# Attention's values matmuls in two bursts of four key tiles, every second step, instead of four of two

## The chip, the cores and the metric

One Trainium2 chip, one of its cores. The metric is device time of one execution in microseconds (us). The engines are TensorE (PE; its weight loads are listed apart, as PEld), VectorE (DVE), ScalarE (ACT), GpSimd (POOL) and SyncE (SP), which issues most DMAs.

## What is computed

```python
x = layernorm(x + einsum('nm,bmd->bnd', adj, x) @ W0 + b0)          # x: 8 x 1024 x 256
q, k, v = x @ Wq + bq, x @ Wk + bk, x @ Wv + bv                     # 8 heads of 32
scores = einsum('bqhd,bkhd->bhqk', q, k) / sqrt(32) + (1 - adj) * -1e9
x = layernorm(x + (softmax(scores) @ v) @ Wo + bo)
```

The first line is layer_norm_1, which the change doesn't touch. The other three are layer_norm_2. All of it is float32; the projections and the scores split their operands into a high and a low part and sum three products, so that they run in the faster fp32r form.

## The kernel before, in words

layer_norm_2 runs 8 batches one after the other (a loop over seven, the last written out). A batch has 16 **sets**: a set is one tile of 128 queries with one group of four heads (HG = 4). A set is four **steps**, one per head, so a batch has 64 steps (STEPS) and two more in which the last ones end. Each engine has its own list of work in order, written by hand: `attention` of each engine runs the same loop over the step number i, with lags that say how far behind the scores the other stages run. Step i does on TensorE, in this order:

- `score(i)` (L1021): two matmuls of 96 rows by 512 columns give 128 queries by 1024 keys in two PSUM banks, one of two slots. It waits until ScalarE has exponentiated step i-2, which used the same slot.
- `project`, second half, and below its first half (L990): three matmuls each for the output projection of one query tile. They stand in the second half of a batch only, in steps 0 and 3 modulo 4.
- `turn(i-2)` (L1048): eight transposes of the probabilities of two steps ago, four key tiles (the even half) into one PSUM bank and four (the odd half) into the next. ScalarE copies the even half to probsT (L772, `take_even`), VectorE the odd half (L868, `take_odd`).
- `turn_recip` (L1055), in steps 1 modulo 4: one transpose of the four heads' reciprocals.
- `attend(s, part)` (L1069): values times probabilities for the set before last. For each key tile there is one matmul per head, with 32 columns of weights, so that four heads lie side by side in the 128 columns. The output of a set gathers in PSUM bank 7 (O_BANK) over all eight key tiles. The profile counts two matmuls for each one of the program here, since float32 runs in two passes.

VectorE does in its round of step i: the output of a set (L881 and L882, two multiplications by the reciprocals, in rounds 2 modulo 4), the mask of step i (L855, a sum with the mask and a minimum in one), the residual of a projection (L889, rounds 0), the reciprocals (L873, rounds 0), the odd copy of step i-2 (L868), the layer norm's statistics (L833, rounds 2). ScalarE does the even copy of step i-2 (L772), the exponential of step i (L779, with the sum read out behind it) and, in rounds 1, the copy of the turned reciprocals (L786). GpSimd widens the reciprocals and makes the low part of the output.

Transposes, reciprocals and projections share a **ring** of three PSUM banks: each entry waits until the entry three before it has been copied out (`wait_ring`). In a set the entries are even and odd of steps 0 to 3 and the reciprocals, which come behind the odd half that is turned in step 1. So in step 2 the even half waits for the even half turned in step 1, and the odd half for the odd half turned in step 1.

`attend` of part 0 waits for the output of the set before (o_ready), as bank 7 is used again, and for both copies of the set's four heads (even_taken, odd_taken); the last part signals av_done, for which the output and the copies of the set after next wait. The lags put part 0 of a set in steps 2 modulo 4 (AV_LAG = 6), then 3, 0 and 1. The last set of a batch stands behind the loop, two parts at once, the projection of tile 6 between them.

Of the kernel before, what the change touches and what calls it, by code (L numbers as in the profile page):

```python
# [458 lines left out]
def layer_norm_2(nc, sb, sem, x1_dram, out, shared, sizes):  # L459
    B, N, D, NT, DC, HALVES, TPH, HD, HG, GROUPS = sizes  # L460
# [6 lines left out]
    SETS = GROUPS * NT  # L467
    PARTS = 3
    T_LAG = 2
    R_LAG = HG - 1 + T_LAG  # L470
    AV_LAG = R_LAG + 1
    O_LAG = AV_LAG + HG
    W_LAG = O_LAG + 1
    S_LAG = W_LAG + 3
# [3 lines left out]
    with ExitStack() as ctx:  # L478
# [72 lines left out]
        def probsT_of(g):  # L551

            return probsT[:, g % 2, :].rearrange("p (h k q) -> p h k q", h=HG, k=NT)
# [16 lines left out]
        def ring_bank(kind, n):  # L570
            return RING_BANK + ring.index((kind, n)) % RING
# [6 lines left out]
        def taken_before(bank, f):  # L578

            return max(n for n in range(f) if qk_banks[n] == bank) + 1  # L580
# [19 lines left out]
        def wait_placed(engine, head, batches):  # L600

            by_pool = sum(PARTS for hd, which in pool_copies if hd == head)
            for semaphore, copies in ((parts_placed[head], 2 * PARTS - by_pool), (placed_by_pool[head], by_pool)):
                if copies:
                    engine.wait_ge(semaphore, 16 * copies * batches)
# [12 lines left out]
        def at(b, per, n):  # L618

            assert n > 0  # L620
            return b * per + n
# [187 lines left out]
        def _(dve):  # L809
# [40 lines left out]
            def attention(b, last):  # L850
# [24 lines left out]
                def output(s):  # L875

                    dve.wait_ge(recipT_ready, at(b, SETS, s + 1))
                    if s >= 1:
                        dve.wait_ge(o_lo_ready, at(b, SETS, s))
                    dve.wait_ge(av_done, at(b, SETS, s + 1))  # L880
                    dve.tensor_tensor(o_full[:], psum[:, O_BANK, 0:P], recipT[:, s % 2], ALU.mult)  # L881
                    dve.tensor_tensor(outputT(s // NT, s % NT)[0], psum[:, O_BANK, 0:P], recipT[:, s % 2], ALU.mult) \  # L882
                       .then_inc(o_ready, 1)
# [8 lines left out]
                for i in range(STEPS + T_LAG):  # L892
                    if i >= O_LAG and (i - O_LAG) % HG == 0:
                        output((i - O_LAG) // HG)
                    if i < STEPS:
# [55 lines left out]
        def _(pe):  # L951
# [58 lines left out]
            def attention(b, last):  # L1010
                def score(i):
                    s, hh = divmod(i, HG)
                    head, qt = HG * (s // NT) + hh, s % NT
                    if i % (HG * NT) < HG:
                        wait_placed(pe, head, b + 1)
                    if i < 2:
                        pe.wait_ge(v_ready, at(b, VF, 2 * i + 2))
                    else:
                        pe.wait_ge(probs_ready, at(b, STEPS, i - 1))
                    for half in range(HALVES):  # L1020
                        ins = pe.matmul(psum[:, 2 * (i % 2) + half, :], q_parts[0:PARTS * HD, head, qt * P:(qt + 1) * P],  # L1021
                                        k_parts[0:PARTS * HD, head, half * BANK:(half + 1) * BANK], start=True, stop=True)
                    ins.then_inc(scores_done, 1)

                def wait_ring(kind, n):

                    position = ring.index((kind, n))
                    if position < RING:

                        pe.wait_ge(qk_lo_ready, at(b, QF, taken_before(RING_BANK + position, QF)))  # L1030
                        return
                    kind, n = ring[position - RING]
                    if kind == "even":
                        pe.wait_ge(even_taken, at(b, STEPS, n + 1))
                    elif kind == "odd":
                        pe.wait_ge(odd_taken, at(b, STEPS, n + 1))
                    elif kind == "recip":
                        pe.wait_ge(recipT_ready, at(b, SETS, n + 1))
                    else:
                        pe.wait_ge(h_ready, at(b, NT, n + 1))  # L1040

                def turn(i):
                    pe.wait_ge(probs_ready, at(b, STEPS, i + 1))
                    for half, kind in enumerate(("even", "odd")):
                        wait_ring(kind, i)
                        for t in range(TPH):
                            kt = half * TPH + t
                            ins = pe.transpose(psum[:, ring_bank(kind, i), t * P:(t + 1) * P],  # L1048
                                               probs[:, i % 2, kt * P:(kt + 1) * P], ident[:])
                        ins.then_inc(turned, 1)  # L1050

                def turn_recip(s):
                    pe.wait_ge(wide_ready, at(b, SETS, s + 1))
                    wait_ring("recip", s)
                    pe.transpose(psum[:, ring_bank("recip", s), 0:P],  # L1055
                                 recip_wide[:].rearrange("p h d -> p (h d)"),
                                 ident[:]).then_inc(recip_turned, 1)

                def attend(s, part):
                    if part == 0:  # L1060
                        if s >= 1:
                            pe.wait_ge(o_ready, at(b, SETS, s))
                        pe.wait_ge(even_taken, at(b, STEPS, HG * (s + 1)))
                        pe.wait_ge(odd_taken, at(b, STEPS, HG * (s + 1)))
                    tiles = range(NT)[part * NT // HG:(part + 1) * NT // HG]
                    for kt in tiles:
                        for hh in range(HG):
                            head = HG * (s // NT) + hh
                            ins = pe.matmul(psum[hh * HD:(hh + 1) * HD, O_BANK, 0:P],  # L1069
                                            v[:, kt, head * HD:(head + 1) * HD], probsT_of(s)[:, hh, kt, :],  # L1070
                                            start=(kt == 0), stop=(kt == NT - 1))
                    if part == HG - 1:
                        ins.then_inc(av_done, 1)

                def project(t, chunks=range(DC)):
                    if chunks[0] == 0:
                        wait_ring("proj", t)
                    if chunks[-1] == DC - 1:
                        pe.wait_ge(o_lo_ready, at(b, SETS, SETS - NT + t + 1))
                    ins = rows_by_weight(ring_bank("proj", t), slice(0, D), lambda g: outputT(g, t), WO, chunks)  # L1080
                    if chunks[-1] == DC - 1:
                        ins.then_inc(proj_done, 1)

                for i in range(STEPS + T_LAG):
                    if i < STEPS:
                        score(i)
                    for f in late.get(i, ()):
                        project_qk(b, f)
                    if i > W_LAG + HG * (SETS - NT) and (i - W_LAG - 1) % HG == 0:
                        project((i - W_LAG - 1) // HG - (SETS - NT), range(DC // 2, DC))  # L1090
                    if i >= T_LAG:
                        turn(i - T_LAG)
                    if i >= R_LAG and (i - R_LAG) % HG == 0:
                        turn_recip((i - R_LAG) // HG)
                    if i >= W_LAG + HG * (SETS - NT) and (i - W_LAG) % HG == 0:
                        project((i - W_LAG) // HG - (SETS - NT), range(0, DC // 2))
                    if i >= AV_LAG:
                        attend((i - AV_LAG) // HG, (i - AV_LAG) % HG)
                    if i >= STEPS and not last:
                        turn_x1(b + 1, i - STEPS)  # L1100

                attend(SETS - 1, 0)
                attend(SETS - 1, 1)
                project(NT - 2)
                attend(SETS - 1, 2)
                attend(SETS - 1, 3)
                if not last:
                    turn_x1(b + 1, 2)
                    turn_x1(b + 1, 3)
                    project_qk(b + 1, 0, b)  # L1110
                    project_qk(b + 1, 1, b)
                project(NT - 1)
                if not last:
                    rest_of_front(b + 1, b)
# [6 lines left out]
            with pe.Fori(0, B - 1) as b:  # L1121
                attention(b, False)
            attention(B - 1, True)


# [21 lines left out]
```

## Time and profile before

| | |
|---|---|
| median of 3 runs | 1618.47 us (1617.93 to 1619.49) |
| the profiled execution, first to last instruction (its span; no other time is given for it) | 1617.2 us |
| PE busy | 1543.8 us, 95% of the span |
| PEld busy | 1229.9 us, 76% |
| DVE busy | 1256.5 us, 78% |
| ACT busy | 1049.3 us, 65% |
| POOL busy | 296.8 us, 18% |
| mean granted clock of TensorE | 0.984 |

How to read it: a busy share is a mean over stages with different limits, and a matmul's row lasts longer than the time to the next matmul, since matmuls are pipelined. What counts on TensorE is the distance from one start to the next. A "[idle before <- who]" at a row's end is the time for which the engine had nothing to do just before, and what ended it; "issue" means that nothing in the profile was waited for.

### The profile page before, as it was taken

To read this page: it belongs to the slowest core of one execution; us is meant where nothing else is said; L and a number is where in the kernel's file an instruction comes from. 1 tells how busy PE (TensorE), PEld (TensorE's weight loads), DVE (VectorE), ACT (ScalarE), POOL (GpSimd) and SP (SyncE) were. 2 spreads that over 40 slices of the span, in tenths; PEclk is the share of its full clock that TensorE was granted. 3 is DMA by queue.
4 is the path that set the end of the run, shared out by engine and by line. 5 is a ranking of instruction groups with operands and counts; after the bars stand their busy time and mean duration, and the time that the engine had idled before them with its cause. 6 is when DMAs were issued, how large, how long until landed. Compare 5 with 4: busy or idle time off the path is not lost.

```text
span 1617.2 us, 42825 instructions
## 1 busy us (share of the span) xinstructions
PE 1543.8 (95%) x15936; PEld 1229.9 (76%) x15936; DVE 1256.5 (78%) x2548; ACT 1049.3 (65%) x1880; POOL 296.8 (18%) x429
## 2 busy tenths in 40 slices
PE   8999996999989999999899989999999999999996
PEld 7888885777867787777677777777777777777775
DVE  5543344998779887998699869996998699968996
ACT  4222112887578766876688758875887588757874
POOL 6223321110211012200220022002210210021001
PEclk9999998999999999999999999999999999999999
DMA  5113135400170008000710063004400350025000
GB/s 198 53 56 101 52 104 130 106 2 2 45 193 2 2 5 231 4 2 2 179 59 2 2 152 86 2 2 124 114 2 2 91 147 2 2 61 149 2 2 28
DMA packets 64717, 101.14 MB, mean 63 GB/s; under 512 B 7536, under 2 KB 50160, under 8 KB 64496
## 3 DMA queue, kind: packets, MB, share of 16 engines
q1 hardware_dynamic: 61040, 88.76, 20.2%
q0 software_dynamic: 3456, 9.44, 2.4%
q8 instruction: 137, 2.24, 0.6%
q14 instruction: 84, 0.69, 0.1%
HBM read 31.07 MB, written 16.78 MB: 30 GB/s over the span
## 4 chain that ended last, share of the span: by engine, by line
PE 72%; DMA 3%; SPq 3%; DVE 3%; issue 2%; ACT 1%; DVEq 0%; ACTq 0%; POOL 0%
PE psum L1048 26%; PE psum L1021 20%; PE psum L1069 18%; PE psum L981 4%; PE psum L990 3%; DMA k_parts<-probsT 3%; SPq L611 3%; PE psum L958 1%; DVE psum L855 1%; PE psum L1055 1%; DVE probsT L821 1%; ACT probsT L738 0%; ACT x L738 0%; ACT probs L779 0%; DVE stats L833 0%
## 5 line engine op out<-in xcount | busy, mean ns | idle before, releaser
L855 DVE CUSTOM_DVE_ANT_0 psum<-psum,mask 128x1024 f32<-128x1024 f32 x512 | 630.8, 1232 | 137.0 <-PE psum L1021 123.9
L779 ACT ACTIVATE probs<-psum,far 128x1024 f32<-128x1024 f32 x512 | 571.4, 1116 | 183.8 <-DVE far L855 181.3
L1048 PE MATMUL psum<-ident,probs 128*128 128x128 f32 x4096 | 531.6, 272 | 0.0
L1048 PEld LDWEIGHTS psum<-ident,probs 128*128 128x128 f32 x4096 | 476.8, 140 | 63.0 <-issue 2.2
L1021 PE MATMUL psum<-k_parts,q_parts 96*128 96x512 f32 x1024 | 376.7, 449 | 37.4 <-DMA k_parts<-probsT 26.9
L868 DVE COPY probsT<-psum 128x512 f32<-128x512 f32 x512 | 348.2, 680 | 12.4 <-PE psum L1048 12.4
L1069 PE MATMUL psum<-probsT,v 128*32 128x128 f32 x8192 | 326.5, 278 | 1.6 <-DVE fT_hi L882 0.7
L772 ACT ACTIVATE probsT<-psum 128x512 f32<-128x512 f32 x512 | 303.1, 592 | 27.5 <-PE psum L1048 22.2
L1021 PEld LDWEIGHTS psum<-k_parts,q_parts 96*128 96x128 f32 x1024 | 155.8, 190 | 141.9 <-issue 119.2
L1069 PEld LDWEIGHTS psum<-probsT,v 128*32 128x32 f32 x8192 | 193.4, 109 | 83.0 <-issue 72.1
L693 POOL TENSOR_TENSOR recip_wide<-recip,ones 128x128 f32<-128x128 f32 x128 | 51.3, 401 | 732.5 <-DVE recip L873 732.5
L701 POOL TENSOR_TENSOR fT_lo<-o_full,fT_hi 128x128 fp32r<-128x128 f32 x112 | 51.4, 459 | 299.3 <-DVE fT_hi L882 299.3
L297 DVE TENSOR_TENSOR fT_lo<-psum,fT_hi 128x512 fp32r<-128x512 f32 x32 | 22.1, 691 | 108.2 <-ACT fT_hi L244 108.2
L410 PE MATMUL psum<-adjT_hi,x_hi 128*128 128x512 f32 x256 | 100.8, 394 | 5.4 <-POOL x_lo L206 5.4
L410 PE MATMUL psum<-adjT_hi,x_lo 128*128 128x512 f32 x256 | 99.9, 390 | 0.0
L410 PE MATMUL psum<-adjT_lo,x_hi 128*128 128x512 f32 x256 | 99.6, 389 | 0.0
L779 ACT ACTIVATION_READ_ACCUMULATOR probs<-psum,far 128x1 f32 x512 | 98.4, 192 | 0.0
L244 ACT ACTIVATE fT_hi<-psum 128x512 fp32r<-128x512 f32 x32 | 19.1, 598 | 117.2 <-PE psum L410 117.2
L990 PE MATMUL psum<-w_hi,fT_hi 128*128 128x256 f32 x240 | 72.9, 304 | 0.0
L855 DVE DVE_READ_ACCUMULATOR2_ANT far<- 128x1 f32 x512 | 72.6, 142 | 0.0
L990 PE MATMUL psum<-w_lo,fT_hi 128*128 128x256 f32 x240 | 67.0, 279 | 0.0
L990 PE MATMUL psum<-w_hi,fT_lo 128*128 128x256 f32 x240 | 67.0, 279 | 0.0
(89 smaller groups left out, 1552.1 us busy)
## 6 DMA issues: line engine op xcount, KB each, us to landing
k_parts<-probsT SPq DMA_DIRECT2D x96, 128.0 KB, 3.4
q_parts<-q_staged SPq DMA_DIRECT2D x96, 128.0 KB, 2.6
k_parts<-x SPq DMA_DIRECT2D x96, 128.0 KB, 2.5
q_parts<-probsT POOLq DMA_DIRECT2D x72, 128.0 KB, 4.6
xin<-in_x SPq DMA_DIRECT2D x8, 1024.0 KB, 6.7
x_rows<-h SPq DMA_DIRECT2D x8, 1024.0 KB, 8.7
x<-x_rows SPq DMA_DIRECT2D x8, 1024.0 KB, 8.0
h<-x_rows SPq DMA_DIRECT2D x8, 1024.0 KB, 5.5
```

The source lines that it names most:

```text
L410: ins = pe.matmul(psum[:, c, :], lhsT, rhs, start=(mt == 0 and n == 0), stop=(mt == NT - 1 and n == 2))
L693: pool.tensor_tensor(recip_wide[:], recip[:, s, :].rearrange("p (h a) -> p h a", a=1) .broadcast_to([P, HG, HD]), ones[:].rearrange("p (a ...
L701: pool.tensor_tensor(low, o_full[:], high.bitcast(F32), ALU.subtract) \
L772: act.activation(probsT_of(s)[:, hh, 0:TPH, :].rearrange("p k q -> p (k q)"), psum[:, ring_bank("even", i), :], ACT.Copy).then_inc(even_ta ...
L779: act.activation(probs[:, i % 2], slot(i), ACT.Exp, bias=far[:, i:i + 1], scale=-1.0, accum_out=sums[:, i // HG, i % HG:i % HG + 1]).then_ ...
L855: dve.tensor_tensor_reduce(slot(i), slot(i), mask[:, i // HG % NT, :], 1.0, FAR, ALU.add, ALU.min, far[:, i:i + 1]).then_inc(masked, 1)
L868: dve.tensor_copy(probsT_of(s)[:, hh, TPH:NT, :].rearrange("p k q -> p (k q)"), psum[:, ring_bank("odd", i), :]).then_inc(odd_taken, 1)
L981: ins = pe.matmul(psum[:, qk_banks[f], :], lhsT, rhs, start=(dc == 0 and n == 0), stop=(dc == DC - 1 and n == 2))
L990: ins = pe.matmul(psum[:, bank, slot_cols], lhsT, rhs, start=(dc == 0 and n == 0), stop=(dc == DC - 1 and n == 2))
L1021: ins = pe.matmul(psum[:, 2 * (i % 2) + half, :], q_parts[0:PARTS * HD, head, qt * P:(qt + 1) * P], k_parts[0:PARTS * HD, head, half * BAN ...
L1048: ins = pe.transpose(psum[:, ring_bank(kind, i), t * P:(t + 1) * P], probs[:, i % 2, kt * P:(kt + 1) * P], ident[:])
L1069: ins = pe.matmul(psum[hh * HD:(hh + 1) * HD, O_BANK, 0:P], v[:, kt, head * HD:(head + 1) * HD], probsT_of(s)[:, hh, kt, :], start=(kt == ...
```

## The change

`attend` gets four key tiles instead of two at a call, and is called in every second step of a set: part 0 in steps 2 modulo 4, part 1 in steps 0. Steps 3 and 1 have no values matmuls. Behind the loop the calls are rewritten so that the last set still has tiles 0 to 3, the projection, tiles 4 to 7.

```diff
     AV_LAG = R_LAG + 1
+    BURSTS = 2
+    BURST_STEPS = HG // BURSTS
...
-                    tiles = range(NT)[part * NT // HG:(part + 1) * NT // HG]
+                    tiles = range(NT)[part * NT // BURSTS:(part + 1) * NT // BURSTS]
...
-                    if part == HG - 1:
+                    if part == BURSTS - 1:
                         ins.then_inc(av_done, 1)
...
-                    if i >= AV_LAG:
-                        attend((i - AV_LAG) // HG, (i - AV_LAG) % HG)
+                    if i >= AV_LAG and (i - AV_LAG) % BURST_STEPS == 0:
+                        attend((i - AV_LAG) // HG, (i - AV_LAG) % HG // BURST_STEPS)
...
                 attend(SETS - 1, 0)
+                project(NT - 2)
                 attend(SETS - 1, 1)
-                project(NT - 2)
-                attend(SETS - 1, 2)
-                attend(SETS - 1, 3)
```

The lines below the first hunk move down by two (L1021 becomes L1023, L1048 L1050, L1069 L1071).

TensorE's order in the middle of a batch, steps 2 and 3 modulo 4 (scores, turns, values), before:

```order
L1021 MATMUL psum<-k_parts,q_parts 128x512 x2
L1048 MATMUL psum<-ident,probs 128x128 x8
L1069 MATMUL psum<-probsT,v 32x128 x8
L1019 REGISTER_ALU
L1021 MATMUL psum<-k_parts,q_parts 128x512 x2
L1048 MATMUL psum<-ident,probs 128x128 x8
L1069 MATMUL psum<-probsT,v 32x128 x8
```

and now:

```order
L1023 MATMUL psum<-k_parts,q_parts 128x512 x2
L1050 MATMUL psum<-ident,probs 128x128 x8
L1071 MATMUL psum<-probsT,v 32x128 x16
L1021 REGISTER_ALU
L1023 MATMUL psum<-k_parts,q_parts 128x512 x2
L1050 MATMUL psum<-ident,probs 128x128 x8
```

The eight values matmuls of step 3 stand in step 2, and the turns of step 3 are followed by the next score.

TensorE's order from the reciprocals' transpose of step 1 to the score of step 2, with the semaphores that are waited for, before:

```order
L1055 MATMUL psum<-ident,recip_wide 128x128 [waits odd_taken,wide_ready]
L1069 MATMUL psum<-probsT,v 32x128 x8
L1019 REGISTER_ALU
L1021 MATMUL psum<-k_parts,q_parts 128x512 [waits probs_ready]
L1021 MATMUL psum<-k_parts,q_parts 128x512
```

and now, through step 2:

```order
L1057 MATMUL psum<-ident,recip_wide 128x128 [waits odd_taken,wide_ready]
L1021 REGISTER_ALU
L1023 MATMUL psum<-k_parts,q_parts 128x512 [waits probs_ready]
L1023 MATMUL psum<-k_parts,q_parts 128x512
L1050 MATMUL psum<-ident,probs 128x128 [waits even_taken,probs_ready]
L1050 MATMUL psum<-ident,probs 128x128 x3
L1050 MATMUL psum<-ident,probs 128x128 [waits odd_taken]
L1050 MATMUL psum<-ident,probs 128x128 x3
L1071 MATMUL psum<-probsT,v 32x128 [waits odd_taken,even_taken,o_ready]
```

No values matmuls stand between the reciprocals' transpose and step 2's score any more; the waits of step 2's turns and of its burst are those of before.

## Rows read from the trace of the kernel before

**Rows 1.** The chain that ended last, share of the span by line.

```profile
PE psum L1048 26%; PE psum L1021 20%; PE psum L1069 18%; PE psum L981 4%; PE psum L990 3%; DMA k_parts<-probsT 3%; SPq L611 3%; PE psum L958 1%; DVE psum L855 1%; PE psum L1055 1%; DVE probsT L821 1%; ACT probsT L738 0%; ACT x L738 0%; ACT probs L779 0%; DVE stats L833 0%
```

**Rows 2.** Busy time by stretch, third batch, steps 9 to 41, 41 to 61.

```profile
core 0: us, PE busy (x) PEld busy (x) DVE busy (x) ACT busy (x) POOL busy (x), PEclk, DMA share, GB/s
635.55:703.87 68.32, 68.32 (x845) 52.38 (x841) 62.37 (x123) 55.50 (x104) 11.40 (x17) 1.00 0.15 43
703.87:750.16 46.29, 46.29 (x560) 36.70 (x556) 41.77 (x87) 35.83 (x66) 4.30 (x10) 1.00 0.01 2
```

**Rows 3.** Timeline of PE, steps 1 and 2: start us, us, what, idle before.

```profile
695.33 0.73 PE L1021 MATMUL psum<-k_parts,q_parts 96*128 96x512 f32 x2
695.89 1.04 PE L1048 MATMUL psum<-ident,probs 128*128 128x128 f32 x8
696.77 0.27 PE L1055 MATMUL psum<-ident,recip_wide 128*128 128x128 f32 x1
696.97 0.64 PE L1069 MATMUL psum<-probsT,v 128*32 128x128 f32 x16
697.54 0.73 PE L1021 MATMUL psum<-k_parts,q_parts 96*128 96x512 f32 x2
698.11 1.04 PE L1048 MATMUL psum<-ident,probs 128*128 128x128 f32 x8
699.08 0.65 PE L1069 MATMUL psum<-probsT,v 128*32 128x128 f32 x16
```

**Rows 4.** Timeline of PEld, the same steps.

```profile
696.66 0.14 PEld L1055 LDWEIGHTS psum<-ident,recip_wide 128*128 128x128 f32 x1
696.97 0.38 PEld L1069 LDWEIGHTS psum<-probsT,v 128*32 128x32 f32 x16 [0.17 <-issue]
697.54 0.30 PEld L1021 LDWEIGHTS psum<-k_parts,q_parts 96*128 96x128 f32 x2 [0.20 <-issue]
```

**Rows 5.** Timeline of PE, the end of the second batch, last set.

```profile
427.59 1.08 PE L1069 MATMUL psum<-probsT,v 128*32 128x128 f32 x32
428.60 1.09 PE L958 MATMUL psum<-ident,x 128*128 128x128 f32 x8
```

**Rows 6.** Timeline of PE, the start of the fourth batch's attention.

```profile
790.79 0.40 PE L981 MATMUL psum<-fT_lo,w_hi 128*128 128x512 f32 x1
791.02 0.63 PE L1021 MATMUL psum<-k_parts,q_parts 96*128 96x512 f32 x2
791.49 0.27 PE L1048 MATMUL psum<-ident,probs 128*128 128x128 f32 x1
```

**Rows 7.** Timeline of PEld, the same place.

```profile
790.79 0.43 PEld L1021 LDWEIGHTS psum<-k_parts,q_parts 96*128 96x128 f32 x2
```

**Rows 8.** Timeline of DVE, its rounds of steps 1 and 2.

```profile
696.25 1.23 DVE L855 CUSTOM_DVE_ANT_0 psum<-psum,mask 128x1024 f32<-128x1024 f32 x1 [0.21 <-PE psum L1021]
...
697.39 0.69 DVE L868 COPY probsT<-psum 128x512 f32<-128x512 f32 x1
698.00 0.28 DVE L881 TENSOR_TENSOR o_full<-psum,recipT 128x128 f32<-128x128 f32 x1
...
698.47 1.23 DVE L855 CUSTOM_DVE_ANT_0 psum<-psum,mask 128x1024 f32<-128x1024 f32 x1
```

**Rows 9.** Timeline, second batch's start, steps 4 to 6, before any values matmul.

```profile
457.92 0.73 PE L1021 MATMUL psum<-k_parts,q_parts 96*128 96x512 f32 x2 [0.59 <-ACT probs L779]
...
459.41 0.19 ACT L779 ACTIVATION_READ_ACCUMULATOR probs<-psum,far 128x1 f32 x1
...
459.65 0.30 PEld L1021 LDWEIGHTS psum<-k_parts,q_parts 96*128 96x128 f32 x2 [0.38 <-ACT probs L779]
459.66 0.73 PE L1021 MATMUL psum<-k_parts,q_parts 96*128 96x512 f32 x2
...
461.50 0.73 PE L1021 MATMUL psum<-k_parts,q_parts 96*128 96x512 f32 x2
```

**Rows 10.** Timeline of ACT, the end of step 2's exponential.

```profile
700.89 0.19 ACT L779 ACTIVATION_READ_ACCUMULATOR probs<-psum,far 128x1 f32 x1
```

**Rows 11.** Timeline of PE, a step 0 with the projection, to its turns.

```profile
729.17 0.73 PE L1021 MATMUL psum<-k_parts,q_parts 96*128 96x512 f32 x2
...
730.10 1.04 PE L1048 MATMUL psum<-ident,probs 128*128 128x128 f32 x8
```

**Rows 12.** Timeline of PEld, the first burst behind the loop, second batch.

```profile
425.69 0.81 PEld L1069 LDWEIGHTS psum<-probsT,v 128*32 128x32 f32 x32 [0.37 <-DVE fT_hi L882]
```

## The prediction

> **What bounds the kernel now.** I read the chain that ended last first. It is almost all TensorE, and 64% of the span are three lines of it: the turns (L1048), the scores (L1021) and the values matmuls (L1069) [rows 1]. I then cut out two stretches of the third batch. From the score of step 9 to that of step 41 TensorE is busy in 68.32 of 68.32 us, from there to step 61 in 46.29 of 46.29, at the full granted clock, 1.00 or 2.4 GHz [rows 2]. These are 8 sets of 8.54 us, and 5 sets of 9.26 us in which the projection stands too. VectorE is busy for 62.37 of the 68.32, so it has some 9% to give. Other batches repeat the pattern: 13 such sets in each of 8 batches, 104 in all.
>
> I call a step by its number modulo 4. The reader should see in TensorE's order of time [rows 3] how one step is made up: from the score to the turns 0.56 to 0.57 us, from the turns to the values burst 0.97, from the burst to the next score 0.57: 2.11 in sum. Step 1 has one more transpose, of the reciprocals, and takes 2.21. On the weight-load side [rows 4] the first load of a burst comes after an idle 0.17 us: the engine empties before it goes from 128-column weights to 32-column ones. Going back costs 0.20 of idle. Each burst pays for both, however many matmuls it holds.
>
> **What the change costs and gives, part by part.** No matmul is added or removed. 15 sets in each batch have four bursts of 16 (profile's count), now two of 32; the last set of a batch already ran in two. So 240 entries and 240 exits go.
>
> The price of a burst of 32 is in the trace, since the last set runs so: 427.59 to 428.60, that is 1.01 us to the next instruction [rows 5]. Two of 16 take 1.14. The step with a burst (steps 2 and 0) now follows a step without one. A score that follows matmuls of its own kind has its weights loaded under the matmul before it: L1021's load starts with the last L981 matmul, at 790.79, and the score starts 0.23 later, one matmul's spacing [rows 6, 7]. From there to the turns it is 0.47, not 0.57. So a step with the double burst takes 0.47 + 0.97 + 1.01 = 2.45. A bare step (3 and 1) takes 0.57, then eight turns, 0.88 as from L1048 to L1055 [rows 3]; I take 0.87, as the next score needs a little less: 1.44. A pair is 3.89 where it was 4.22, so TensorE alone would save 0.33 a pair, some 0.65 a set.
>
> At the bare step the rule to weigh is in the Trainium skill, TensorE: Matmul & The Clock Gate, Part 3 (The mechanism): a weight load overlaps matmuls in flight only where its row group differs. Scores use rows 0 to 95, turns 0 to 127, so by that rule the score's load would wait for the turns to end. The row at 790.79 speaks against it, since L981 uses all rows too [rows 7]. By the row the sum is the one below; by the rule it is that of the second rival.
>
> Now what takes its place. Step 2's turns need, for their odd half, the PSUM bank that VectorE's copy of step 3's odd half frees (the ring of three banks, whose order the reciprocals' slot shifts there). VectorE does that copy in its round of step 1, behind the mask of step 1. Counted from step 1's score at 695.33: mask at +0.92, copy from +2.06 to +2.75 [rows 8]. A semaphore takes 0.05 to reach TensorE: the exponential's last part ended at 459.60, the waiting load started at 459.65 [rows 9]. So the odd half's weights load at +2.80 at the earliest. Before, that load came at 2.21 + 0.57 + 0.44 - 0.11 = +3.11 (0.11 is what a load leads its matmul by [rows 3, 4]), 0.3 after the bank was free. Now step 1 is bare and takes 1.44 + 0.11, and the load would come at 1.55 + 0.47 + 0.44 - 0.11 = +2.35. It waits 0.45.
>
> From there the set runs on: load at 2.80, matmul 2.91, burst 0.53 later at 3.44, step 3's score at 4.45, step 0's at 5.89, and 2.45 later step 1 again, at **8.34 where it was 8.54**. Three more waits lie close by, and I count them at nothing:
> - The burst of step 2 waits for the output of the set before. That ends at +3.14, when the next mask starts [rows 8], so 3.19 against 3.44. Without this cover a late output costs its delay.
> - The score of step 0 waits for step 2's exponential. That mask starts at +3.14 behind the output, the exponential's end came 2.61 after such a mask, at 701.08 [rows 10], so +5.75, and 5.80 with the semaphore. TensorE wants the load at 5.89 - 0.11 = 5.78. It is level; 0.1 later would cost 0.1 a set.
> - VectorE's mask of step 0 can start at 5.89 + 0.82 = 6.71 (0.92 less the 0.10 by which that score is shorter), but step 3's mask started at 5.37 and with its copy takes 1.83, so it starts at 7.20. With mask, reciprocals and copy it ends at 9.09; the mask of step 1 needs it at 8.34 + 0.92 = 9.26. VectorE's own work per set is four masks (1.14), four copies (0.61 to 0.69), output (0.47) and reciprocals (0.09), 7.8.
>
> Sets with the projection get the same matmuls in steps 3 and 0: from score to turns 0.93 there instead of 0.57 [rows 11], and as much in step 3, on both sides of the comparison. So 9.06 against 9.26.
>
> The sum: 104 sets by 0.20 is 20.8 us. The first set of a batch is still held by the start-up, where steps take 1.74 to 1.84 [rows 9]; I count it at 0. At the end of a batch the burst behind the loop waited 0.37 for an output whose values matmuls now end a step earlier [rows 12]; I count 0.2 of it, 1.6 over eight batches (0 to 3). av_done comes a step earlier, and nobody waits for it in the middle; no DMA and no other engine's instruction moves. Together 22.4. The profiled execution's span is 1617.2, so 1594.8; the median of the runs shown is 1.3 above that, so **1596 us**. An error of 0.1 a set, in the odd bank's wait or in a bare step, is 10.4 us, so the forecast's own range is 1585 to 1607.
>
> **Rivals.**
> - *Full gain.* The odd bank is no hold, for instance because VectorE gets its mask earlier in the new rhythm; then TensorE alone sets the time. 0.65 by 104 is 67 us: 1550. For it: VectorE's 7.8 fit into the 7.9 that are left. Against it: the copy ends 2.75 after step 1's score, and no row shows a mask before +0.92. Only a copy that ends at +2.30 would do.
> - *No gain.* The weights of a score are not loaded under the turns before it. Then step 3 to step 0 costs 0.09 more at the entry and 0.10 more in the score, the set is 8.53, and what is left is a gain of 1 us and the 1.6 at the ends: 1616. Against it speaks the load at 790.79 [rows 7]; for it, that no row of before has a score behind turns that waited for nothing else. This is the case in which the rule named above would hold.
> - *Slower: bare steps run at VectorE's pace.* The only steps without a burst that the trace has are at a batch's start, and there TensorE waits for the exponential in each, 457.92 to 459.66 to 461.50, up to 1.84 a step [rows 9]. If bare steps take 1.84 in the middle too, the set is 2 x (2.45 + 1.84) + 0.11 = 8.69, 0.15 more than now, or 15.6 us: 1632 with the gain at the ends. It decides from bare steps of 1.77 us on. For it: VectorE needs 1.83 for a mask and a copy, more than the 1.44. Against it: the double steps give it 2.45 each, and only every other step is bare.
> - *Nothing moves.* A burst of 16 program matmuls could lose within itself what the entry saves. The burst at 427.59 shows it does not [rows 5]. 1618.
>
> **How the numbers follow.** The forecast has 0.64, the full gain 0.11, no gain 0.10, slower 0.12, nothing 0.03. A measurement of this kernel tells 0.2%, 3.2 us, from no change. Faster: the forecast and the full gain, 0.75. Same: no gain and nothing, 0.13. Slower: 0.12. The range reaches from 1580, under the forecast's own range and a part of the way to the full gain, to 1617, which takes in no gain; outside lie the slower case and most of the full gain.
>
> **What would show it.** In the changed profile bursts are x32 in every second step at 1.01 to 1.02 us, and L1069's idle loads of 0.17 are about half as many. Bare steps 3 and 1 take about 1.44. TensorE's weight loads at the turns (L1048, now L1050) wait about 0.4 to 0.5 us once a set for VectorE's odd copy, in step 2; there is no such wait now. The set takes 8.34 and 9.06. Wrong is the forecast if that wait is missing (full gain), if loads of scores idle behind turns without a semaphore to wait for (no gain), or if every bare step waits for an exponential (slower).

## The result, and the profile after

The changed kernel takes **1594.85 us** (median of 4 runs, 1590.50 to 1595.72), the kernel before 1618.98 beside it (1617.93 to 1621.28). The ratio is 0.9843, its 95% interval 0.983 to 0.9855: faster by 1.6%. The forecast was 1596.

The stretches that answer to [rows 2], steps 9 to 41 and 41 to 61 of the third batch, from score to score, are now these (the columns are those of [rows 2]):

```profile
626.16:692.55 66.39, 65.09 (x845) 52.16 (x841) 60.93 (x123) 55.93 (x105) 11.38 (x17) 1.00 0.17 47
692.55:737.62 45.07, 44.16 (x560) 36.59 (x556) 41.46 (x88) 36.07 (x67) 4.49 (x11) 1.00 0.01 2
```

The reader should see two things. The 8 sets without the projection take 66.39 / 8 = 8.30 us where they took 8.54, and the 5 with it 9.01 where they took 9.26. And TensorE, which was busy in all of 68.32, now idles for 1.30 of the 66.39: it no longer sets the time alone. The granted clock is 1.00 in both, as before.

From there I went to TensorE's order of time in one set. This is the timeline of PE, steps 1, 2, 3 and the head of step 0 (start us, us, what, idle before); it answers to [rows 3]:

```profile
675.97 0.73 PE L1023 MATMUL psum<-k_parts,q_parts 96*128 96x512 f32 x2
676.54 1.04 PE L1050 MATMUL psum<-ident,probs 128*128 128x128 f32 x8
677.41 0.27 PE L1057 MATMUL psum<-ident,recip_wide 128*128 128x128 f32 x1
677.44 0.71 PE L1023 MATMUL psum<-k_parts,q_parts 96*128 96x512 f32 x2
677.99 0.62 PE L1050 MATMUL psum<-ident,probs 128*128 128x128 f32 x4
678.78 0.66 PE L1050 MATMUL psum<-ident,probs 128*128 128x128 f32 x4 [0.17 <-DVE probsT L870]
679.36 1.08 PE L1071 MATMUL psum<-probsT,v 128*32 128x128 f32 x32
680.38 0.73 PE L1023 MATMUL psum<-k_parts,q_parts 96*128 96x512 f32 x2
680.94 1.04 PE L1050 MATMUL psum<-ident,probs 128*128 128x128 f32 x8
681.74 0.71 PE L1023 MATMUL psum<-k_parts,q_parts 96*128 96x512 f32 x2
...
683.25 1.08 PE L1071 MATMUL psum<-probsT,v 128*32 128x128 f32 x32
684.26 0.50 PE L1023 MATMUL psum<-k_parts,q_parts 96*128 96x512 f32 x1
```

The eight turns of step 2 fall apart in two rows of four. The second four come 0.79 after the first where four spacings are 0.44. The weight loads of the same place, which answer to [rows 4], say whom they waited for:

```profile
677.41 0.30 PEld L1023 LDWEIGHTS psum<-k_parts,q_parts 96*128 96x128 f32 x2
677.95 0.42 PEld L1050 LDWEIGHTS psum<-ident,probs 128*128 128x128 f32 x4 [0.24 <-issue]
678.78 0.42 PEld L1050 LDWEIGHTS psum<-ident,probs 128*128 128x128 f32 x4 [0.41 <-DVE probsT L870]
679.36 0.81 PEld L1071 LDWEIGHTS psum<-probsT,v 128*32 128x32 f32 x32 [0.17 <-issue]
680.37 0.30 PEld L1023 LDWEIGHTS psum<-k_parts,q_parts 96*128 96x128 f32 x2 [0.20 <-issue]
...
681.71 0.30 PEld L1023 LDWEIGHTS psum<-k_parts,q_parts 96*128 96x128 f32 x2
```

VectorE's side, answering to [rows 8]: its rounds of steps 1 and 2, and the mask of step 3.

```profile
676.89 1.23 DVE L857 CUSTOM_DVE_ANT_0 psum<-psum,mask 128x1024 f32<-128x1024 f32 x1 [0.24 <-PE psum L1023]
...
678.04 0.69 DVE L870 COPY probsT<-psum 128x512 f32<-128x512 f32 x1
678.64 0.28 DVE L883 TENSOR_TENSOR o_full<-psum,recipT 128x128 f32<-128x128 f32 x1
678.84 0.28 DVE L884 TENSOR_TENSOR fT_hi<-psum,recipT 128x128 fp32r<-128x128 f32 x1
679.03 1.22 DVE L857 CUSTOM_DVE_ANT_0 psum<-psum,mask 128x1024 f32<-128x1024 f32 x1
...
681.30 1.23 DVE L857 CUSTOM_DVE_ANT_0 psum<-psum,mask 128x1024 f32<-128x1024 f32 x1 [0.44 <-PE psum L1023]
```

The odd copy ends at 678.04 + 0.69 = 678.73, and the load that waited for its bank starts at 678.78. The ends of ScalarE's exponentials of steps 0 and 2 matter too:

```profile
677.16 0.19 ACT L781 ACTIVATION_READ_ACCUMULATOR probs<-psum,far 128x1 f32 x1
...
681.44 0.19 ACT L781 ACTIVATION_READ_ACCUMULATOR probs<-psum,far 128x1 f32 x1
```

Step 2's exponential ends at 681.63, and the load of step 0's score, which waits for it, starts at 681.71. The semaphore takes 0.05 of these 0.08, so this score has 0.03 to spare at most. Over the execution the wait for the odd copy is the largest of TensorE's that was not there before (the view of who waited for whom; total us, times, longest):

```profile
PEld psum L1050 <- DVE probsT L870: 47.9, 119, 0.4
PEld psum L1071 <- issue: 40.2, 240, 0.2
```

The second row is the idle time at the entry of the bursts: 240 entries, where the kernel before had 72.1 us in 432.

### The profile page after: what moved, and what is told of

The parts are those of the page before. It is cut to its first block, busy times and chain, and to the rows that moved or that the text cites. A ratio compares the mean times of both kernels' runs of the same rounds, so it can differ in the third digit from the quotient of the medians.

```text
span 1588.4 us, 42825 instructions
## 1 busy us (share of the span) xinstructions
PE 1491.4 (94%) x15936; PEld 1225.0 (77%) x15936; DVE 1235.4 (78%) x2548; ACT 1050.8 (66%) x1880; POOL 296.0 (19%) x429
## 3 DMA queue, kind: packets, MB, share of 16 engines
q1 hardware_dynamic: 61040, 88.76, 20.8%
## 4 chain that ended last, share of the span: by engine, by line
PE 57%; issue 10%; DVE 9%; SPq 3%; DMA 3%; DVEq 1%; ACT 1%; ACTq 0%; POOL 0%
PE psum L1050 19%; PE psum L1071 16%; PE psum L1023 15%; DVE probsT L870 4%; PE psum L983 4%; SPq L613 3%; DMA k_parts<-probsT 3%; PE psum L992 3%; DVE psum L857 2%; DVE far L857 1%; PE psum L960 1%; DVE probsT L823 0%; ACT probsT L740 0%; ACT x L740 0%; ACT probs L781 0%
## 5 line engine op out<-in xcount | busy, mean ns | idle before, releaser
L1050 PE MATMUL psum<-ident,probs 128*128 128x128 f32 x4096 | 559.7, 274 | 19.7 <-DVE probsT L870 19.1
L1050 PEld LDWEIGHTS psum<-ident,probs 128*128 128x128 f32 x4096 | 468.1, 141 | 119.7 <-DVE probsT L870 47.9
L1023 PE MATMUL psum<-k_parts,q_parts 96*128 96x512 f32 x1024 | 370.0, 443 | 37.9 <-DMA k_parts<-probsT 27.0
L1071 PE MATMUL psum<-probsT,v 128*32 128x128 f32 x8192 | 276.7, 276 | 5.5 <-DVE fT_hi L884 5.5
L1071 PEld LDWEIGHTS psum<-probsT,v 128*32 128x32 f32 x8192 | 208.0, 109 | 48.6 <-issue 40.2
L1023 PEld LDWEIGHTS psum<-k_parts,q_parts 96*128 96x128 f32 x1024 | 157.0, 192 | 98.8 <-issue 76.3
```

What stands on the lines that cost most here:

```text
L1071: ins = pe.matmul(psum[hh * HD:(hh + 1) * HD, O_BANK, 0:P], v[:, kt, head * HD:(head + 1) * HD], probsT_of(s)[:, hh, kt, :], start=(kt == ...
```

## The experiments

**The theory.** A burst of values matmuls costs TensorE about 0.33 us for going in and out, whatever it holds; the change removes two of four in a set. Some 0.4 us of that is given back, because TensorE now comes to step 2's odd half before VectorE has copied out what stands in its PSUM bank. A second hold lies level with the first: VectorE's output of a set stands ahead of step 2's mask, so that output, mask and exponential reach step 0's score at the same time as TensorE. **The rivals:** only one of the two holds counts; or the gain doesn't come from the entries and exits at all; or the steps without a burst run at VectorE's pace.

### The price of going in and out: bursts cut in two

```diff
-                        turn(i - T_LAG)
+                        turn(i - T_LAG, (0,))
+                    if i >= AV_LAG:
+                        attend((i - AV_LAG) // HG, (i - AV_LAG) % HG, (0,))
+                    if i >= T_LAG:
+                        turn(i - T_LAG, (1,))
...
-                        attend((i - AV_LAG) // HG, (i - AV_LAG) % HG)
+                        attend((i - AV_LAG) // HG, (i - AV_LAG) % HG, (1,))
```

In the kernel before, `turn` takes the halves that it is to do and `attend` the key tiles.

> The kernel before with each burst cut in two, one key tile between the even and the odd half of the turns and one behind the odd half, so 480 more changes into the 32-column weights and as many back, with the same matmuls. Main theory (each burst pays for its entry and exit, 0.33 us, whatever it holds): 480 x 0.33 = 158 us more, 1777; 1740 to 1790 with what the unequal neighbours make of it. Rival (the price is paid only where a score follows a burst, 0.2 us, or by a matmul's own length): no more than 20 us above the kernel before, 1618 to 1640.

Measured: 1771.19 us (4 runs) against 1620.71, ratio 1.0924 (1.0904 to 1.0945). That is 150.5 us for 480 more changes, **0.31 us each** (0.29 in the middle of a batch, where a set without the projection takes 9.70 us instead of 8.54 and holds four changes more). The work is the same, so the price is that of the changes. It is seen twice in every step, in the timeline of PEld (one step 1: the burst between the halves of the turns, the odd half, the burst behind it, and the score of step 2):

```profile
734.17 0.16 PEld L1070 LDWEIGHTS psum<-probsT,v 128*32 128x32 f32 x8 [0.17 <-issue]
734.53 0.42 PEld L1049 LDWEIGHTS psum<-ident,probs 128*128 128x128 f32 x4 [0.20 <-issue]
...
735.22 0.16 PEld L1070 LDWEIGHTS psum<-probsT,v 128*32 128x32 f32 x8 [0.17 <-issue]
735.58 0.30 PEld L1021 LDWEIGHTS psum<-k_parts,q_parts 96*128 96x128 f32 x2 [0.20 <-issue]
```

Entry 0.17, exit 0.20, also where turns and not a score follow: the rival that only a score behind a burst pays is out.

### The odd bank set free: the reciprocals' transpose in step 2

```diff
-    R_LAG = HG - 1 + T_LAG
-    AV_LAG = R_LAG + 1
+    R_LAG = HG + T_LAG
+    AV_LAG = R_LAG
...
-        ring += [("proj", NT - 2), ("proj", NT - 1)]
+        ring += [("recip", SETS - 1), ("proj", NT - 2), ("proj", NT - 1)]
...
+                take_recip(SETS - 1)
...
+                turn_recip(SETS - 1)
                 attend(SETS - 1, 0)
```

> The changed kernel with the reciprocals' transpose moved from step 1 to step 2, behind that step's turns, which shifts the ring so that step 2's odd half no longer waits for VectorE's copy of step 1's round (it then waits for ScalarE's earlier copy). Main theory (the odd bank's wait is one of two holds that lie level; the other runs over the output, step 2's mask and its exponential to the score of step 0): the wait of TensorE's turns on the odd copy goes from about 0.4 us a set to nearly none, but sets without the projection stay at 8.2 to 8.3 us, those with it fall by about 0.2 to 8.8; the time is 1583 to 1593, against 1594 for the changed kernel. Rival (the odd bank is the only hold): sets fall to 7.9 and 8.6, and the time is 1550 to 1560.

Measured: 1596.38 us (5 runs, 1594.0 to 1596.67), ratio 0.9846 (0.983 to 0.9861). The same two stretches:

```profile
629.75:695.89 66.14, 66.11 (x844) 53.40 (x840) 61.08 (x124) 56.27 (x105) 11.44 (x17) 1.00 0.15 42
695.89:741.60 45.71, 45.37 (x560) 37.16 (x556) 41.47 (x85) 36.36 (x66) 4.55 (x11) 1.00 0.01 2
```

Without the projection a set is 66.14 / 8 = 8.27, as the theory of two holds said; the rival's 7.9 is out. TensorE's wait has changed its place. The view of who waited for whom now has the bursts wait for the output:

```profile
PEld psum L1072 <- DVE fT_hi L885: 27.6, 112, 1.3
```

In the middle of a batch this is 0.20 at a time, of which 0.17 stand ahead of every burst, so little of it is the output's. What holds the set is the score of step 0, as this set shows (turns and score of steps 1 and 3):

```profile
671.66 1.04 PE L1051 MATMUL psum<-ident,probs 128*128 128x128 f32 x8
672.46 0.72 PE L1024 MATMUL psum<-k_parts,q_parts 96*128 96x512 f32 x2
...
675.88 1.04 PE L1051 MATMUL psum<-ident,probs 128*128 128x128 f32 x8
676.57 0.19 ACT L781 ACTIVATION_READ_ACCUMULATOR probs<-psum,far 128x1 f32 x1
676.82 0.30 PEld L1024 LDWEIGHTS psum<-k_parts,q_parts 96*128 96x128 f32 x2
```

From the turns to the next score it is 0.80 in step 1 and 0.94 in step 3, because the score's load there starts right behind the end of step 2's exponential, 676.57 + 0.19 = 676.76, and the semaphore's 0.05.

With the projection a set is 45.71 / 5 = 9.14, where 8.8 was expected: longer than the 9.01 of the changed kernel, and the time lies above the 1583 to 1593 that was expected. The timeline of step 3 shows why. In the shifted ring the projection's bank is the one that held the reciprocals, and ScalarE copies these only behind the exponential of step 2:

```profile
729.20 0.19 PEld L993 LDWEIGHTS psum<-w_hi,fT_hi 128*128 128x128 f32 x1 [0.30 <-ACT recipT L788]
```

### The same edit on the kernel before

> Control: the kernel before (four bursts) with the reciprocals' transpose moved as in the first experiment. In the kernel before, the odd bank was free 0.3 us ahead of the load that needs it, so both theories expect no change: 1615 to 1622, sets 8.54 us. If it moved the time by itself, the experiment with both edits would not show what the holds cost the changed kernel.

Measured: 1630.62 us (10 runs) against 1621.41, ratio 1.0056 (1.0038 to 1.0075). That is a miss: slower by about 9 us, not unchanged. In the trace the sets without the projection are 8.54 us, as expected, and those with it 9.47 instead of 9.26; 5 by 0.21 by 8 batches is 8.4 us. So the edit is neutral where no projection stands, and has a price of its own where one does, by the wait on the reciprocals' copy (L991 on ACT L786, 42 times). The sets without projection are therefore the ones from which the holds are read.

### The output one round earlier

```diff
-    O_LAG = AV_LAG + HG
-    W_LAG = O_LAG + 1
+    O_LAG = AV_LAG + HG - 1
+    W_LAG = O_LAG + 2
...
-                output(SETS - 2)
```

The changed kernel makes this possible: the last values matmul of a set now ends a step earlier.

> The changed kernel with VectorE's output of a set done one round earlier (round 1, ahead of the mask, where VectorE waits for the score anyway). Main theory: the odd bank's wait stays as it is and holds the set alone, so sets stay at 8.25 to 8.3 and 9.0 us, the time at 1588 to 1595. Rival (the output ahead of step 2's mask is what holds): sets 7.9 and 8.6, 1550 to 1560.

Measured: 1594.88 us (5 runs), ratio 0.9841 (0.9827 to 0.9856), the same as the changed kernel. Sets are 8.35 and 9.02. The wait on the odd bank stays, 53.0 us in 120 times instead of 47.9 in 119. The second hold is gone:

```profile
675.29 0.20 ACT L781 ACTIVATION_READ_ACCUMULATOR probs<-psum,far 128x1 f32 x1
...
675.96 0.30 PEld L1022 LDWEIGHTS psum<-k_parts,q_parts 96*128 96x128 f32 x2
```

Step 2's exponential ends at 675.49, 0.47 ahead of the load of step 0's score. So this hold alone is not what binds either. The edit has a small price: the output now stands ahead of step 1's mask, which starts 0.99 behind its score (670.15 to 671.14) where it was 0.92, and the odd copy comes later by about as much.

### Both edits

> Both edits. Main theory (two level holds, and nothing else near them): TensorE runs without waits in the middle of a batch, or VectorE's 7.8 us of work a set become the bound: sets 7.85 to 8.0 without the projection, 8.55 to 8.7 with it, 1550 to 1567 us. Rival (a third hold lies behind, the exponential of every bare step as at a batch's start): sets stay above 8.15, 1580 or more.

Measured: **1566.69 us** (5 runs, 1563.31 to 1568.44) against 1620.71, ratio 0.9662 (0.9646 to 0.9678). Each edit alone gave nothing, and both together give 28 us more than the change.

```profile
621.22:685.98 64.76, 64.76 (x845) 53.41 (x841) 60.18 (x123) 55.71 (x105) 11.37 (x17) 1.00 0.15 43
685.98:729.83 43.85, 43.85 (x559) 37.08 (x555) 41.52 (x87) 35.92 (x67) 4.46 (x11) 1.00 0.01 2
```

By its rows TensorE is busy in all of both stretches again. Sets are 64.76 / 8 = 8.10 and 8.77, 0.1 longer than expected, though the time lies just inside what was expected. TensorE's steps without a wait, as the changed kernel has them, would make 7.87: twice 1.36 and 2.52, and 0.11 for the reciprocals. The traced set shows two places where the other 0.2 goes (steps are told from score to score):

```profile
670.99 0.19 ACT L781 ACTIVATION_READ_ACCUMULATOR probs<-psum,far 128x1 f32 x1
...
671.23 0.30 PEld L1023 LDWEIGHTS psum<-k_parts,q_parts 96*128 96x128 f32 x2
...
671.92 0.68 DVE L871 COPY probsT<-psum 128x512 f32<-128x512 f32 x1
...
672.73 0.14 PEld L1057 LDWEIGHTS psum<-ident,recip_wide 128*128 128x128 f32 x1
```

The score of step 2 comes right behind an exponential: the sum of step 0's is read out until 671.18, the load starts at 671.23, and step 1 takes 1.44 where the bare step 3 takes 1.36. Step 2 takes 2.77, 0.25 more than the double step 0, for a transpose of the reciprocals that cost 0.11 in step 1. In the shifted ring this transpose takes the bank of step 1's odd half, so a part of the odd bank's hold is still there: its load starts at 672.73, behind VectorE's copy, which ends at 672.60. That it waits for this copy is read from the order of the ring and these rows; no run takes the wait away.

### One burst of eight key tiles

```diff
-    BURSTS = 2
+    BURSTS = 1
...
-                attend(SETS - 1, 1)
```

> The changed kernel with all eight key tiles of a set in one burst of 64 in step 2, three bare steps behind it. Main theory (what bounds is the way through VectorE from step to step, once TensorE's long step starves it): the burst lasts 1.88 us, step 3's score comes about 4.4 us behind step 1's mask, and VectorE then has its masks of steps 3, 0 and 1 in a row; the set is about 9.0 us, longer than the 8.54 of the kernel before, and the time 1650 to 1690. Rival (each burst that goes saves TensorE 0.33 us more, whatever the steps look like): sets of 7.7 to 8.0, 1555 to 1575.

Measured: 1635.13 us (4 runs) against 1621.41, ratio 1.0094 (1.0064 to 1.0124): slower than the kernel with four bursts, as the main theory had it, but short of the 1650 to 1690 that it gave. A set without the projection is 8.87 us where 9.0 was expected, one with it 9.11, which is even less than the 9.26 of before. The timeline shows the bare steps behind the long burst (scores of steps 3, 0, 1 and 2, and VectorE's masks of steps 3 and 0):

```profile
681.67 0.73 PE L1023 MATMUL psum<-k_parts,q_parts 96*128 96x512 f32 x2
...
682.60 1.23 DVE L857 CUSTOM_DVE_ANT_0 psum<-psum,mask 128x1024 f32<-128x1024 f32 x1 [1.31 <-PE psum L1023]
...
683.03 0.71 PE L1023 MATMUL psum<-k_parts,q_parts 96*128 96x512 f32 x2
...
684.35 1.22 DVE L857 CUSTOM_DVE_ANT_0 psum<-psum,mask 128x1024 f32<-128x1024 f32 x1
...
685.26 0.73 PE L1023 MATMUL psum<-k_parts,q_parts 96*128 96x512 f32 x2 [0.64 <-ACT probs L781]
...
687.00 0.74 PE L1023 MATMUL psum<-k_parts,q_parts 96*128 96x512 f32 x2
```

VectorE idles for 1.31 behind the long burst. Step 3 is bare and takes 1.36. Step 0 takes 2.23, as the score of step 1 waits for the exponential of step 3, which the long burst has made late. Step 1 takes 1.74, as much as lies between VectorE's two masks (1.75): this one bare step of the three runs at VectorE's pace, as the prediction's slower rival had it.

## Why the prediction was right, and where it was off

- **A pair of steps saves TensorE 0.33 us.** Right: a pair without a wait takes 3.88 (680.38 to 684.26) where 3.89 was put and 4.22 was measured before. The cut bursts give 0.31 for a change in and out. In the changed kernel the double burst takes 679.36 to 680.38, 1.02 us, where 1.01 was put.
- **A bare step takes 1.44, a double one 2.45.** Both sizes were off, and the errors cancel: the bare step takes 1.36 (680.38 to 681.74), the double one 2.52 (681.74 to 684.26). From the score to the turns of the double step it is 0.54 where 0.47 was put, and from the turns to its score 0.80 where 0.87 was put. So that the pair fits to 0.01 is luck in part. The mechanism was right: a score's weights are loaded under the turns before it, as the load at 681.71 starts while the last turn, recorded until 681.98, is in flight. This settles the second rival. The rule of the Trainium skill that was weighed there, TensorE: Matmul & The Clock Gate, Part 3 (The mechanism), would have had that load wait; the trace disagrees.
- **The odd bank's wait.** Right in place and size. From step 1's score at 675.97 the copy ends at +2.76 (2.75 was put), the load starts at +2.81 (2.80), idle before it is 0.41 (0.45). Behind it things run 0.05 faster than put: the burst at +3.39 (3.44), step 3's score at +4.41 (4.45), step 1 again at +8.29 (8.34). Between them step 0's score comes at +5.77 (5.89), by the bare step that was put too long. The 0.05 is lost right behind the wait: I added 0.11 between a load and its matmul, but here both rows start at 678.78, and from there to the burst, at 679.36, it is 0.58 where 0.64 was put.
- **The set.** The step whose size was off: 0.20 a set was put for 104 sets, 20.8 us; measured are (68.32 - 66.39) + (46.29 - 45.07) = 3.15 us a batch, 25.2 in eight.
- **The ends of a batch.** Off the other way: 1.6 us was put, 0 to 3. From the first score of one batch to that of the next the mean fell by 3.17 us, from 168.10 to 164.93, of which the 13 sets are 3.15: the ends gave nothing in sum. The wait that was to shrink grew: the first bursts behind the loop wait 7.4 us in 8 times for the output, where it was 3.6 in 8. The set from step 5 to step 9, whose head is still the start-up, became longer by 0.10 (8.26 to 8.36), where 0 was put. The errors in the set and at the ends partly cancel, by luck: 25.2 for 22.4, and the medians say 24.1.
- **Three waits counted at nothing.** The output's was covered as put, and the score of step 0 came level with its exponential, as was put too (0.03 to spare at most). The two edits show what that means: neither gives anything alone, both 28 us. So the full gain failed not by one hold but by two, and the rival's condition, that the odd bank is no hold, is not enough: with that hold taken away the set stays at 8.27. Its example, a copy that ends at +2.30, is not tested by this, as output and mask behind such a copy would come earlier too. Two more waits of step 2 are not in the prediction's list. Its score starts right behind step 0's exponential (which ends at 677.35, the load starts at 677.41), and this is the hold of 0.08 left with both edits. The load of its even half idles for 0.24, 121 times in all, at no cost that shows: the turns start 0.55 behind the score, where it is 0.54 in step 0.
- **The slower rival** did not come: the bare steps take 1.36, and 1.47 with the reciprocals. With one long burst one bare step of three does run at VectorE's pace.

## What to carry to other kernels

A change of TensorE between 128-column and 32-column weights has a price of its own, here about 0.3 us for in and out with bursts of 8 and of 32 alike, so small matmuls are worth gathering; but gathering made the steps unequal here, and the engines behind TensorE then needed their slack at the wrong moment. Before gathering, follow the buffers and the in-order work of the other engines through one period, from one long step to the next, and look for more than one way of the same length: where two holds are level, as here, freeing one gives nothing, and only freeing both shows what was there. A move in a ring of buffers changes who waits for whom in places that have nothing to do with it, so try it on the kernel before as well.

## What the runs showed of the hardware

- An entry into 32-column weights left 0.17 us without a weight load and an exit 0.20, alike in front of scores and of turns, and 0.31 us in all by the time. The Trainium skill, TensorEngine Tiling (Array Packing), Key Properties, says that a change of the tiling mode drains TensorE; these idle times agree. Between weights of 128 and of 96 rows, both of 128 columns, no such gap is seen (the load at 681.71).
- I had not expected that less time lies behind a stalled load than behind a flowing one: from a load of turns that waited to the burst behind them it is 0.58 us (678.78 to 679.36), where the lead of a load (0.11) and the spacing from turn to burst (0.53) of the flowing case add up to 0.64.
